# Start loads in turn and filling units spread evenly in a transformer layer kernel on eight cores

**Trace summary.** The page is one execution under the profiler, slowest core; times in us unless marked ns, Lnnn a source line. Parts: engine busy times, 40 slices in busy tenths (PEclk is TensorE's granted clock), DMA queues, the critical chain, the costliest instruction groups (busy, mean ns, idle before and its releaser), DMA issues.

```text
span 1508.3 us, 24461 instructions; the slowest of 8 cores (1496.0 to 1508.3 us)
## 1 busy us (share of the span) xinstructions
PE 1405.5 (93%) x7842; PEld 766.5 (51%) x7986; DVE 772.8 (51%) x1301; ACT 581.6 (39%) x770; POOL 117.1 (8%) x96
## 2 busy tenths in 40 slices
PE   1588499999999999999999999998999999999999
PEld 1355374475475466466456457443444444444444
DVE  4565226846845855976985995885630010110111
ACT  4354156666666645545545555554420000000000
POOL 1000000000000000000000000001411122122110
PEclk9999799999999999999999999999999999999999
DMA  9940534344443332386386465319455263355254
GB/s 266 176 148 30 62 63 100 70 99 98 85 97 73 75 53 29 94 145 126 99 137 130 99 121 122 94 44 264 133 144 198 65 152 133 74 140 123 83 153 128
DMA packets 173130, 170.58 MB, mean 113 GB/s; under 512 B 72400, under 2 KB 138064, under 8 KB 170832
## 3 DMA queue, kind: packets, MB, share of 16 engines
q1 hardware_dynamic: 104416, 113.17, 27.0%
q0 software_dynamic: 57792, 33.56, 17.5%
q10 hardware_dynamic: 10800, 22.29, 4.1%
HBM read 157.45 MB, written 36.70 MB: 129 GB/s over the span
## 4 chain that ended last, share of the span: by engine, by line
PE 76%; DVE 10%; DMA 6%; issue 4%; SPq 2%; ACT 1%; DVEq 0%; POOL 0%; ACTq 0%; POOLq 0%
PE pj L350 20%; PE pj L340 14%; PE sc L466 7%; PE sc L449 5%; PE pj L466 4%; PE pv L466 4%; DVE tt L646 3%; PE pv L449 3%; PE pj L449 3%; PE pj L330 3%; DMA wq_s<-wq 2%; PE sc L384 2%; PE pv L408 2%; PE pv L407 2%; PE sc L383 2%
## 5 line engine op out<-in xcount | busy, mean ns | idle before, releaser
L552 ACT ACTIVATE et<-sc,bias 128x1024 bf16<-128x1024 f32 x320 | 314.4, 984 | 221.8 <-PE sc L384 135.5
L340 PE MATMUL pj<-wv_s,xnT 128*128 128x256 bf16 x2048 | 244.5, 274 | 18.1 <-DMA wv_s<-wv 17.7
L350 PE MATMUL pj<-xnT,wk_s 128*128 128x512 bf16 x1001 | 240.9, 382 | 16.8 <-DMA wk_s<-wk 15.7
L350 PE MATMUL pj<-xnT,wq_s 128*128 128x512 bf16 x1002 | 241.2, 382 | 2.8 <-DMA wq_s<-wq 1.8
L340 PEld LDWEIGHTS pj<-wv_s,xnT 128*128 128x128 bf16 x2048 | 199.7, 98 | 56.9 <-issue 18.6
L350 PEld LDWEIGHTS pj<-xnT,wk_s 128*128 128x128 bf16 x1024 | 100.0, 98 | 131.5 <-issue 18.8
L646 DVE TENSOR_TENSOR tt<-rr,tab_s 128x1024 bf16<-128x1024 bf16 x128 | 156.8, 1225 | 13.7 <-DVE rr L640 0.5
L350 PEld LDWEIGHTS pj<-xnT,wq_s 128*128 128x128 bf16 x1024 | 100.0, 99 | 117.4 <-issue 5.8
L666 DVE TENSOR_TENSOR acc<-acc,et 128x1024 f32<-128x1024 f32 x96 | 118.9, 1239 | 49.2 <-ACT et L552 46.9
L522 ACT ACTIVATE rr<-pj 128x512 bf16<-128x512 f32 x128 | 76.1, 595 | 143.1 <-PE pj L350 138.8
L732 DVE TENSOR_TENSOR ob<-sc,xa 128x512 f32<-128x512 f32 x32 | 22.1, 692 | 185.1 <-PE sc L466 185.1
(11 more groups left out here) (96 smaller groups left out, 1529.0 us busy)
## 6 DMA issues: line engine op xcount, KB each, us to landing
wst<-wf SPq DMA_DIRECT2D x64, 512.0 KB, 4.6
xst<-x SPq DMA_DIRECT2D x16, 1024.0 KB, 8.6
xa<-x SPq DMA_DIRECT2D x64, 256.0 KB, 3.9
y<-ob ACTq DMA_DIRECT2D x64, 256.0 KB, 3.8
wk_s<-wk POOLq DMA_DIRECT2D x8, 1024.0 KB, 11.5
wq_s<-wq POOLq DMA_DIRECT2D x8, 1024.0 KB, 12.6
wv_s<-wv POOLq DMA_DIRECT2D x8, 1024.0 KB, 10.6
wtT_scr<-wtT SPq DMA_DIRECT2D x32, 256.0 KB, 3.9
```

Source lines behind the costliest of these rows:

```text
L340: mm = e.matmul(bank[:, (k // 16) * 256:(k // 16 + 1) * 256], cols(xnT, eb * S + tile * 128, 128, NT * S), cols(wv, eb * 256, 256, NT * 25 ...
L350: mm = e.matmul(bank[:, :], cols(w, s * 256 + (a % 2) * 128, 128, NT * 256), cols(xnT, s * S + c * 512, 512, NT * S), start=(s == 0), stop ...
L552: e.activation(out=ET[x % NET][:, 0:n], in_=sc[:, 0:n], func=AF.Exp, scale=INV_SQRT_D, bias=bias3[:, :]).then_inc(aE, 1)
```

**Old kernel.**

| | us |
|---|---|
| median of 3 runs (1510.5 to 1532.96) | 1511.84 |
| profiled execution | 1509.87 |
| its span on the slowest core | 1508.3 |
| TensorE busy | 1405.5 (93%) |
| VectorE busy | 772.8 (51%) |
| ScalarE busy | 581.6 (39%) |
| GpSimd busy | 117.1 (8%) |

**Reference program.**

```
x: (8, 2048, 2048) f32;  16 heads of 128
xn = layernorm(x)
q, k, v = xn @ wq, xn @ wk, xn @ wv;  q, k = rope(q), rope(k)
attn = softmax(q k^T / sqrt(128), causal)
attention = (attn v) @ wo
scale = mean(|weight|)
w = clip(round(weight / (scale + 1e-10)), -1, 1) * scale
y = x + attention + xn @ w^T + bias
```

**Patch.** The x loads and the three weight slices of pair 0 wait for each other in turn. The start's units and transposes get a new order (K, V, then Q of the first positions). Three buffers hold normalised tiles instead of two, and normalising and its statistics on ScalarE are called one event earlier. ScalarE runs one Ln ahead of the first tile. The rope table comes in four pieces, and three of the four constants come later. The filling units from pair 1 to the FFN's first block are dealt evenly over all ring iterations. Pair 1's V slice no longer waits for the whole start. The first block's bias is added in the output projection's last block, not in the ring.

```diff
-for c_ in range(CH):
-    UNITS += [("K", 0, c_), ("Q", 0, c_), ("K", 1, c_), ("Q", 1, c_), ("V", 0, 2 * c_), ("V", 0, 2 * c_ + 1)]
+UNITS += [("K", 0, 0), ("K", 1, 0), ("V", 0, 0), ("V", 0, 1), ("V", 0, 2), ("V", 0, 3), ("K", 0, 1), ("K", 1, 1)]
+UNITS += [("Q", 0, 0), ("Q", 1, 0), ("Q", 0, 1), ("Q", 1, 1)]
+UNITS += [("V", 0, 4), ("V", 0, 5), ("K", 0, 2), ("K", 1, 2), ("Q", 0, 2), ("Q", 1, 2)]
+UNITS += [("V", 0, 6), ("V", 0, 7), ("K", 0, 3), ("K", 1, 3), ("Q", 0, 3), ("Q", 1, 3)]
...
-FILL = [[] for _ in range(R)]
...
+STEPS = [(u, s) for u in range(NSTART, NPROJ + NT) for s in range(1 if UNITS[u][0] == "QS" else 16)]
+FILL = [STEPS[len(STEPS) * i // R:len(STEPS) * (i + 1) // R] for i in range(R)]
...
+START = [("T", 0), ("T", 1), ("T", 2), ("T", 3), ("U", 0), ("U", 1), ("T", 4), ("T", 5), ("U", 2), ("U", 3), ("U", 4),
+         ("T", 6), ("T", 7), ("U", 5), ("U", 6), ("T", 8), ("U", 7), ("T", 9), ("U", 8), ("T", 10), ("U", 9), ("T", 11),
+         ("U", 10), ("U", 11), ("U", 12), ("T", 12), ("U", 13), ("T", 13), ("U", 14), ("T", 14), ("U", 15), ("T", 15)]
+START += [("U", u_) for u_ in range(16, NSTART)]
...
-        st, t = area([(f"xst{i}", [128, E], F32) for i in range(4)] + [(f"xnn{i}", [128, E], BF16) for i in range(2)])
+        st, t = area([(f"xst{i}", [128, E], F32) for i in range(4)] + [(f"xnn{i}", [128, E], BF16) for i in range(3)])
...
-                    t = start_tile(k + 2)
+                    t = start_tile(k + 3)
                     if t is not None:
                         normalize(t)
-                    t = start_tile(k + 3)
+                    t = start_tile(k + 4)
                     if t is not None:
                         rstd_of(t)
...
-                    if a < 4 * NT:
-                        e.wait_ge(gB, a + 1)
+                    if a < NT:
+                        e.wait_ge(dXa[a % 4], 16 * (a // 4 + 1))
                     else:
-                        e.wait_ge(dXa[a % 4], 16 * (a // 4 + 1))
+                        e.wait_ge(gB, a - NT + 1)
...
-                e.wait_ge(dX[2], 16)
+
                 load_w(wk, wk_d, 0, dWk)
+                e.wait_ge(dX[0], 32)
+                load_w(wv, wv_d, 0, dWv)
+                e.wait_ge(dX[2], 32)
                 load_w(wq, wq_d, 0, dWq)
-                load_w(wv, wv_d, 0, dWv)
                 for g in range(1, NP):
 
-                    if g == 1:
-                        e.wait_ge(pU, NSTART)
-                    else:
-                        e.wait_ge(pU, last_unit_of_pair("V", g - 1) + 1)
+                    e.wait_ge(pU, last_unit_of_pair("V", g - 1) + 1)
...
+                    if t == 4:
+                        e.wait_ge(dWk, 16)
+                    if t == 6:
+                        e.wait_ge(dWv, 16)
+                    if t == 8:
+                        e.wait_ge(dWq, 16)
...
-                    if i == FIRST_R[14]:
+                    if i == IT_K + 1:
 
                         e.wait_ge(dSw, 16 * NQ)
-                        e.wait_ge(pU, NPROJ)
+                        e.wait_ge(pU, UNIT_OF[("K", H - 1, CH - 1)] + 1)
                         load_wt(0, 0)
                         e.wait_ge(vQ, 3 * NQ)
                         e.wait_ge(dTw, 16 * NQ)
-                        e.wait_ge(vR, len(ROPES))
-                        load_bias(0)
                         for a in range(4):
                             load_xa(a)
```

More of the change, by code:

```diff
@@ L141 @@
-ENDS = [[u for u, s in f if s == (0 if UNITS[u][0] == "QS" else 15)] for f in FILL]
[L144 to L151, removed]
+STEPS = [(u, s) for u in range(NSTART, NPROJ + NT) for s in range(1 if UNITS[u][0] == "QS" else 16)]
+FILL = [STEPS[len(STEPS) * i // R:len(STEPS) * (i + 1) // R] for i in range(R)]
@@ new lines @@
+ENDS = [[u for u, s in f if s == (0 if UNITS[u][0] == "QS" else 15)] for f in FILL]
+END_IT = {u: i for i in range(R) for u in ENDS[i]}
+for r_ in range(R):
+    k_, h_, c_, j_ = RING[r_]
+    if k_ != "RS" and h_ >= 2:
+        assert END_IT[UNIT_OF[("Q", h_, c_)]] <= r_ - 5 and END_IT[UNIT_OF[("K", h_, c_)]] <= r_ - 5
+        assert END_IT[UNIT_OF[("V", h_ // 2, 7)]] <= r_ - 2
+IT_K = END_IT[UNIT_OF[("K", H - 1, CH - 1)]]
+IT_Q = END_IT[NPROJ - 1]
+START = [("T", 0), ("T", 1), ("T", 2), ("T", 3), ("U", 0), ("U", 1), ("T", 4), ("T", 5), ("U", 2), ("U", 3), ("U", 4),
+         ("T", 6), ("T", 7), ("U", 5), ("U", 6), ("T", 8), ("U", 7), ("T", 9), ("U", 8), ("T", 10), ("U", 9), ("T", 11),
+         ("U", 10), ("U", 11), ("U", 12), ("T", 12), ("U", 13), ("T", 13), ("U", 14), ("T", 14), ("U", 15), ("T", 15)]
@@ L152 @@
+START += [("U", u_) for u_ in range(16, NSTART)]
+for k_, (ev_, x_) in enumerate(START):
+    if ev_ == "U":
+        top_ = 2 * UNITS[x_][2] + 1 if UNITS[x_][0] == "V" else 4 * UNITS[x_][2] + 3
+        assert START.index(("T", top_)) < k_
 NS = len(START)
@@ L198, in build_nc @@
         keep = lambda st: ctx.push(st.pop_all())
-        st, (xnT, tri, one, idn, onf, epsv, bias3, accw, accr, scl, thr, nthr) = area([
+        st, (xnT, tri, one, idn, onf, epsv, bias3, lnw, accw, accr, scl, thr, nthr) = area([
             ("xnT", [128, NT * S], BF16), ("tri_s", [128, 128], BF16), ("one_s", [128, 128], BF16),
             ("idn_s", [128, 128], BF16), ("onf_s", [128, 128], F32), ("epsv", [128, 1], F32),
-            ("bias3", [128, 1], F32), ("accw", [128, NQ], F32), ("accr", [128, 1], F32),
+            ("bias3", [128, 1], F32), ("lnw", [128, 1], F32), ("accw", [128, NQ], F32), ("accr", [128, 1], F32),
             ("scl", [128, 1], F32), ("thr", [128, 1], F32), ("nthr", [128, 1], F32)])
@@ L209, in build_nc @@
         keep(st)
-        st, (wk, wq, wv, v0) = area([("wk_s", [128, NT * 256], BF16), ("wq_s", [128, NT * 256], BF16),
-                                     ("wv_s", [128, NT * 256], BF16), ("v0", [128, NT * 256], BF16)])
+        st, (wk, wv, wq, v0) = area([("wk_s", [128, NT * 256], BF16), ("wv_s", [128, NT * 256], BF16),
+                                     ("wq_s", [128, NT * 256], BF16), ("v0", [128, NT * 256], BF16)])
         st.close()
@@ L237, in build_nc @@
         keep(st)
-        st, t = area([(f"xst{i}", [128, E], F32) for i in range(4)] + [(f"xnn{i}", [128, E], BF16) for i in range(2)])
-        XS, XN = t[0:4], t[4:6]
+        st, t = area([(f"xst{i}", [128, E], F32) for i in range(4)] + [(f"xnn{i}", [128, E], BF16) for i in range(3)])
+        XS, XN = t[0:4], t[4:7]
         st.close()
@@ L273, in build_nc @@
         aE, aI, aU, aT, aR, aN, aQ = [sem(n) for n in ("aE", "aI", "aU", "aT", "aR", "aN", "aQ")]
+        aW = sem("aW")
         vM, vA, vD, vC, vX, vR, vN = [sem(n) for n in ("vM", "vA", "vD", "vC", "vX", "vR", "vN")]
@@ L279, in build_nc @@
         dX = [sem(f"dX{i}") for i in range(4)]
-        dC, dTab = sem("dC"), sem("dTab")
+        dC, dC2, dTab = sem("dC"), sem("dC2"), [sem(f"dTab{i}") for i in range(CH)]
         dWk, dWq, dWv = sem("dWk"), sem("dWq"), sem("dWv")
@@ L290, in build_nc @@
         dBs = [sem("dBs0"), sem("dBs1")]
-        NCONST = 4 * 16
         def cols(t, off, n, width):
@@ L303, in transpose_tile @@
                     if t == 0:
-                        e.wait_ge(dC, NCONST)
+                        e.wait_ge(dC, 16)
                     e.wait_ge(aN, t + 1)
@@ L310, in transpose_tile @@
                             mm = e.transpose(TP[(2 * t + hf) % 4][:, b * 128:(b + 1) * 128],
-                                             XN[t % 2][:, (8 * hf + b) * 128:(8 * hf + b + 1) * 128], idn[:, :])
+                                             XN[t % 3][:, (8 * hf + b) * 128:(8 * hf + b + 1) * 128], idn[:, :])
                         mm.then_inc(pT, 1)
@@ L421, in _ @@
                             unit_step(x, s)
+                e.wait_ge(dC2, 3 * 16)
                 scores(0)
@@ L482, in rstd_of @@
                     e.wait_ge(vAg, t + 1)
-                    if t == 0:
-                        e.wait_ge(v0s, 2)
                     if t >= 4:
@@ L495, in normalize @@
                     e.wait_ge(aR, 2 * t + 2)
-                    if t >= 2:
-                        e.wait_ge(pT, 2 * (t - 2) + 2)
-                    e.activation(out=XN[t % 2][:, :], in_=XS[t % 4][:, :], func=AF.Identity,
+                    if t >= 3:
+                        e.wait_ge(pT, 2 * (t - 3) + 2)
+                    e.activation(out=XN[t % 3][:, :], in_=XS[t % 4][:, :], func=AF.Identity,
                                  scale=rstd[t % 4][:, :], bias=nb[t % 4][:, :]).then_inc(aN, 1)
@@ L560, in magnitudes @@
                                  accum_out=accw[:, k:k + 1]).then_inc(aQ, 1)
+                e.wait_ge(v0s, 2)
+                e.activation(out=lnw[:, :], in_=epsv[:, :], func=AF.Ln).then_inc(aW, 1)
                 for k in range(-4, NS):
@@ L640, in rotate @@
                     e.tensor_copy(rr[64:128, 512:1024], rr[0:64, 0:512]).then_inc(vC, 1)
-                    if q == 0:
-                        e.wait_ge(dTab, 16)
+                    if h == 0 and kind == "K":
```

(42 more changed lines are left out.)

**Effect.** New time over old: 0.986, so faster.

The changed kernel takes 1490.69 us (median of 4 runs, 1490.2 to 1491.23) against 1511.84 us for the kernel before, measured again beside it: ratio 0.986, 95% interval 0.984 to 0.9879, so 21.2 us less. The profiled execution took 1491.23 us, its slowest core (core 6) 1489.5 us; before it was core 4 with 1508.3 us. In some executions the cores of one die run at a lower clock and up to a sixth slower; these are left out of every ratio, median and difference here, which leaves 1511.84 us for the kernel before in this comparison, 1510.70 us beside the first four experiments and 1512.10 us beside the last.

A forecast was written before the change was run, and what follows sets the result against it. TensorE was taken to set the time, with gains only in the start and the last head pair: 1512 - 13 - 10 = 1489 us, 1472 to 1508 us eight times in ten.

The forecast's parts named there:

- 13 us for the start: Start: issuing pair 1's V slice after unit 19 leaves about 4 of 17.7 us of wait, 13 us won.
- 10 us for the last pair: Last head pair: even filling and the moved bias mostly remove gaps of 7.6 and 7.9 us, plus 2 us smaller ones.
- almost without gaps: Start, after x tile 8: 17 units (61 us) and eight transposes follow, so the start units end near 165 us.
- The empty iterations: Last head pair before the change: eight iterations without filling, then 7.6 us FFN tile wait and 7.9 us idle.
- The middle of the ring: Long middle stretch: TensorE is busy 840 of 860 us, so spreading the same matmuls over more iterations buys almost nothing.
- The way to slower: Start: load turns starve TensorE until x tile 8, start ends 36 us later, 1525 us; slower by over 2%: 0.03.

The follow-up runs named there:

- the first four experiments: Changed kernel with pair 1's V slice late again, 1503.3 us; with old load rule, 1496.2; with old filling, 1502.73; kernel before with early V slice only, 1499.65.
- the last: Changed kernel with the start of before (order, load rule, two normalised buffers), but pair 1's V slice still early: 1490.18 us, ratio 0.9857.

**Why the prediction was right.**

**The main cause.** Two waits of TensorE were removed, and a ladder of kernels shows what each is worth. In the kernel before, TensorE stood for 17.7 us at the end of the start (8.8 to 12.6 us on the other cores) until pair 1's V slice landed. That kernel with only this slice issued earlier (and the V units moved ahead of K and Q in the last position block, so that it can be) took 1499.65 us against 1510.70 us beside it: 11 us won. With the even filling, the loads for the FFN block moved with it, and the moved bias as well (and the later constants, the table in pieces and the first Ln), it took 1490.18 us against 1512.10 us: 21.9 us, so another 11 us; there TensorE's idle time in the last head pair falls (12.2 to 5.0 us in the full change). With all the rest of the new start (loads in turn, the new order of units, a third normalised buffer), 1490.69 us against 1511.84 us: 21.2 us, nothing more. Each of these gains is good to about 3 us by the intervals of the ratios. Taken out of the changed kernel, the early slice costs 12.6 us and the even filling with its loads about 12 us.

**The total.** 1489 us was forecast, within 2%; 1490.7 us was measured, and both terms (13 us for the start, 10 us for the last pair) stand close to the 11 and 11 us of the ladder. Part of this is luck, as the next paragraphs show: in the start two errors cancel, and the wait in the last pair has another cause than the one named.

**The start: right sum, two wrong steps.** The prediction had the V slice leave after unit 19, with about 4 of its 17.7 us of wait remaining and the start units ending near 165 us. The wait is zero: issued at 161.0 us, the slice landed in 9.6 us, while four units still ran. The 19.6 us of the trace before had been read as the time of a slice nearly alone; they were those of one slice of three, since V, K and Q of pair 1 were issued within 2.3 us there, and of the slowest core, as the seven others took 10.6 to 14.4 us. But the start units ended at 174.2 us. The step that failed is that units and transposes would follow "almost without gaps" once x tile 8 had left. Tile 8 left at 65.9 us, earlier than the 80 to 90 us forecast, for the same misreading: the V and Q slices of pair 0 took 11.6 and 10.6 us in their turns; but from then on tiles 9 to 11 followed each other in rounds of 6.1 to 7.45 us, a chain through VectorE's rotation, statistics and evacuation and ScalarE's copies and normalising. Such a round holds one transposed tile and one unit, some 4.5 us of TensorE's work, and loads that come earlier do not shorten it. From tile 8's transpose to the start's end 87.2 us passed, 72.4 us of them busy, at a mean granted clock of 0.92; the forecast had 61 us for the 17 units, plus the transposes. The errors (4 us too much wait, 9 us too early an end) partly cancel; the first filling matmul moved from 187.5 to 176.75 us.

**The rest of the new start pays nothing at the end.** The old order and load rule with the early slice and the even filling began the filling at 169.8 us on the slowest core, 7 us earlier than the changed kernel (3 us on the mean of the cores), and its median time is the same: its FFN tile waited 7.2 us instead of 4.3, which is part of the reason. With the new order but without the turns the kernel took 1496.2 us, 5.5 us more, so the turns repair what the new order needs rather than win time.

**The last pair: right size, wrong cause in part.** The empty iterations were named, and the FFN tile's wait of 7.6 us was put on VectorE's output and partly on the bias. With the bias moved and the old filling kept, that wait is 7.5 to 10.0 us on seven cores, so the bias does not explain it. VectorE itself waits there, for 1.2 us for GpSimd's bias but for 9.8 us for an output buffer whose store to DRAM has not landed. VectorE's waits in the last pair, the kernel before from 1010 to 1070 us:

```profile
DVE ob L732 <- DMA yp_scr<-ob: 9.8, 1, 9.8
...
DVE ob L732 <- POOL xa L786: 1.2, 1, 1.2
```

and the changed kernel in the same stretch:

```profile
DVE ob L734 <- DMA yp_scr<-ob: 10.3, 1, 10.3
```

In SyncE's queue of the kernel before, the first store stands behind four bulk copies whose issuing alone takes 25 us, 23.6 of it for the first:

```profile
1021.11 25.47 SPq L911 DMA_DIRECT2D ot<-outT_scr  x4
1046.68 0.37 SPq L917 DMA_DIRECT2D yp_scr<-ob  x1
```

In the changed kernel the copies are issued at 1018.55 us in 1.85 us, and the first store follows at 1021.35 us; the slowest of the stores still took 21.9 us to land (median about 2.5 us). Three output buffers hide part of this, and in the changed kernel TensorE waited 4.3 us for it on the slowest core and not at all on four others. The Trainium skill, "DMA: Bandwidth & Descriptors", section "Queues, rings and completion order", says that SyncE's transfers share one row of rings and that each DMA engine takes the descriptors of a ring in order. That agrees with a store of 256 KB taking 21.9 us behind bulk loads of the same queue and about 2.5 us without them; no run here put the store on another queue. The order of the queue is the same on all cores, though, and in the changed kernel the slowest store took 15.8 to 17.3 us on the four cores that did not wait and 20.7 to 22.0 us on the four that did: the queue's order alone does not make the wait.

**The middle of the ring: right.** From the first filling matmul to the last head pair TensorE was idle for 7.7 us of 822 before and 9.8 us of 796 after: spreading the same matmuls over more iterations saves no idle time where TensorE has work anyway.

**The way to slower** needed each hand-over of the turns to cost 12 us more than estimated. They cost less than estimated, and this did not occur.

**What stays open.** What slows the stores on four of the cores beyond the order of their queue (the cores' common traffic, GpSimd's 2 MB load for the output projection beside them) was not separated, and neither was the part that the shift of the loads for the FFN block has in the filling's gain.

**What to carry to other kernels.**

Look for the load whose issue waits for the last user of a whole stage, though its buffer is free earlier: moving that buffer's users forward and narrowing one wait was worth 11 us here. An earlier start is worth its time only if nothing behind it waits for something that does not move along: of 7 us won at the start on the traced core, about half was given back in the ring, where the wait for a store grew by 2.9 us, and the median times show none of it. A wait on an engine's output has to be followed one step further, to what that engine itself waits for. And a transfer's time should be read on all cores before a forecast is built on it: 19.6 us on one core were 10.6 to 14.4 us on the seven others.

**What was not expected of the hardware.**

- In the changed kernel, one core of each pair 0/1, 2/3, 4/5 and 6/7 is 9.5 to 12.3 us slower than the other, and the slower one is not always the same: 1477.0 and 1486.5, 1488.7 and 1476.4, 1476.9 and 1488.2, 1489.5 and 1477.7 us. In the kernel before it is 8.6 to 9.9 us. The slow ones start filling at 173.1 to 176.7 us, the fast ones at 169.0 to 170.8 us, and only the slow ones wait for the FFN store (3.1 to 4.5 us). The later start is not needed for it: in the kernel with the old order, the early slice and the even filling, all eight start filling at 168.0 to 170.4 us, four of them wait 5.4 to 7.2 us for the store, the others 2.0 us at most; the four end at 1484.7 to 1486.1 us, the others at 1475.2 to 1478.6 us. The metric is set by the core that loses. The Trainium skill, "HBM Reference", section "Specifications (TRN2)", says that the two cores of a domain share its bandwidth; the spans fit that, but no run here had one core of a pair idle or shows which cores form a domain.
- The same load of a V slice, 1024 KB as written, took 19.6 us on the slowest core and 10.6 to 14.4 us on the seven others when two more slices were issued within 2.3 us of it, and 9.4 to 10.8 us when the next came 7 us later. Issuing the needed one first, with some us of lead, shortened it on all cores but one, and most where it was longest.
- Behind the 17.7 us wait for the V slice, TensorE's granted clock in the kernel before was at its lower level, 0.50 (1.2 GHz) from 180 to 190 us, and the first 16 V matmuls took 3.57 us; the first 14 in the changed kernel, at 1.00, took 1.69 us. TensorE had done nothing from 170 to 180 us, where the clock fell. The windows before, then after:

```profile
170.00:180.00 10.00, 0.00 (x0) 0.00 (x0) 0.00 (x0) 0.99 (x1) 1.20 (x2) 0.59 1.02 107
180.00:190.00 10.00, 2.50 (x12) 1.75 (x13) 0.00 (x0) 0.00 (x0) 0.00 (x0) 0.50 1.31 144
```

```profile
180.00:190.00 10.00, 9.89 (x83) 7.99 (x84) 3.62 (x7) 6.13 (x10) 0.00 (x0) 1.00 0.61 80
```
